# Conditioning vectors and bias rows of an eight-core transformer kernel: dot products on VectorE, broadcast rows by DMA, and another order of steps

**Profile.** The page is one execution under the profiler, slowest core; times in us unless marked ns, Lnnn a source line. Parts: engine busy times, 40 slices in busy tenths (PEclk is TensorE's granted clock), DMA queues, the critical chain, the costliest instruction groups (busy, mean ns, idle before and its releaser), DMA issues.

```text
span 264.1 us, 7026 instructions; the slowest of 8 cores (258.7 to 264.1 us)
## 1 busy us (share of the span) xinstructions
PE 233.4 (88%) x2825; PEld 160.6 (61%) x2825; DVE 142.3 (54%) x360; ACT 132.2 (50%) x199; POOL 75.0 (28%) x180
## 2 busy tenths in 40 slices
PE   7497789999999999989999799898885699988886
PEld 6337444555665588678787687766672233466655
DVE  4565999976572260523615464734553995054240
ACT  2245245576479434283587664646340067912541
POOL 6139422224221030221207524311182232020020
PEclk9999999999799995999999999999997757999999
DMA  5477505123010230330000000000051000000000
GB/s 132 133 175 188 155 3 140 53 55 95 8 49 1 62 100 2 75 98 0 0 2 0 1 0 2 2 2 2 1 159 53 1 1 3 3 0 2 0 2 20
DMA packets 10548, 11.81 MB, mean 45 GB/s; under 512 B 2196, under 2 KB 7557, under 8 KB 10518
## 3 DMA queue, kind: packets, MB, share of 16 engines
q10 hardware_dynamic: 3024, 5.93, 8.5%
q1 hardware_dynamic: 6310, 3.76, 5.6%
q0 software_dynamic: 1184, 1.68, 2.3%
HBM read 6.90 MB, written 0.13 MB: 27 GB/s over the span
## 4 chain that ended last, share of the span: by engine, by line
PE 59%; DVE 17%; ACT 9%; issue 8%; DMA 4%; POOL 2%; ACTq 0%; POOLq 0%; DVEq 0%
PE bank L1326 8%; DVE mx L993 7%; PE bank L1387 4%; PE bank L1299 3%; PE bank L1364 3%; PE bank L1338 3%; PE bank L1304 3%; PE bank L1265 2%; PE bank L1517 2%; PE bank L1268 2%; PE bank L1480 2%; PE bank L1417 2%; PE bank L1235 2%; PE bank L1311 2%; PE bank L1213 2%
## 5 line engine op out<-in xcount | busy, mean ns | idle before, releaser
L993 DVE TENSOR_REDUCE mx<-bank 128x2 f32<-128x1024 f32 x48 | 56.1, 1217 | 13.3 <-PE bank L1268 7.8
L746 ACT ACTIVATE pr<-bank 128x1024 f32<-128x1024 f32 x48 | 47.1, 1026 | 32.2 <-PE bank L1304 20.4
L591 POOL TENSOR_TENSOR rstd<-var,eps_pow 128x2 f32<-128x2 f32 (+1 forms) x17 | 11.1, 654 | 77.2 <-DVE var L953 77.2
L1517 PE MATMUL bank<-ones 128*128 128x128 f32 x182 | 27.8, 290 | 1.0 <-DVE mx L993 1.0
L1517 PEld LDWEIGHTS bank<-ones 128*128 128x128 f32 x182 | 24.3, 201 | 4.3 <-DVE mx L993 2.5
L1326 PE MATMUL bank<-pr,va 128*32 128x256 f32 x384 | 25.9, 397 | 0.2 <-ACT pr L746 0.2
L1006 DVE TENSOR_REDUCE xf<-bank 128x8 f32<-128x616 f32 x16 | 12.0, 793 | 24.4 <-PE bank L1343 18.5
L1030 DVE TENSOR_TENSOR x<-x,bank 128x128 f32<-128x128 f32 (+1 forms) x15 | 5.2, 349 | 26.6 <-PE bank L1508 13.9
L1326 PEld LDWEIGHTS bank<-pr,va 128*32 128x32 f32 x384 | 10.7, 113 | 10.2 <-issue 4.1
L720 ACT ACTIVATE xt<-bank,affine 128x256 f32<-128x256 f32 (+1 forms) x17 | 8.8, 527 | 12.5 <-DVE affine L867 7.5
L1364 PE MATMUL bank<-qx,kblk 32*77 32x128 f32 x320 | 11.8, 281 | 2.9 <-DVE xmtb L1013 1.6
(11 more groups left out here) (263 smaller groups left out, 489.9 us busy)
## 6 DMA issues: line engine op xcount, KB each, us to landing
held_last_w<-last_w ACTq DMA_DIRECT2D x4, 358.0 KB, 3.1
ks<-qp POOLq DMA_DIRECT2D x16, 64.0 KB, 2.4
ks<-qp SPq DMA_DIRECT2D x12, 64.0 KB, 2.9
qs<-qp SPq DMA_DIRECT2D x12, 64.0 KB, 2.5
held_late_w<-late_w ACTq DMA_DIRECT2D x2, 320.0 KB, 3.1
va<-setup_m ACTq DMA_DIRECT2D x2, 320.0 KB, 3.1
ks<-setup_o ACTq DMA_DIRECT2D x2, 298.5 KB, 3.0
qs<-qp POOLq DMA_DIRECT2D x9, 64.0 KB, 2.4
```

The lines of the kernel that those rows point to most:

```text
L746: act.activation(pr[:, at:at + 2, :], wide(k), ACT.Exp, scale=SCALE).then_inc(act_done, 1)
L993: dve.tensor_reduce(dst[:, :, g, qb], b[:, :, :], AX.X, ALU.max).then_inc(dve_done, 1)
L1517: pe.matmul(dummy[:, 0:P], ones[:, :], ones[:, :], start=True, stop=True)
```

**Starting point.**

| | us |
|---|---|
| median of 3 runs | 262.8 (262.54 to 263.46) |
| span of the profiled execution, slowest core | 264.1 |
| spans of the cores in it | 258.7 to 264.1 |
| PE, DVE, ACT, POOL busy | 233.4, 142.3, 132.2, 75.0 |
| instructions of PE, DVE, ACT, POOL | 2825, 360, 199, 180 |

**Task.**

```
mod  = cond @ adaLN_W + adaLN_b            # layer 0: 9 vectors of 128: shifts, scales, gates
ss   = silu(cond) @ Wss + bss              # layer 2: shift and scale of queries, of keys and values
c3   = silu(cond) @ W_mod + b_mod          # layer 3: 6 vectors: shifts, scales, gates
x    = ln(x) * (1 + scale) + shift         # a shift and a scale act per feature
x    = x + gate * (attn_out @ W + b)       # a gate acts per output feature
h    = silu([x, evidence, cond] @ e_w1[e] + e_b1[e])    # cond's part of it is one vector ("anchor")
g    = sigmoid(...)
x    = x + g * (sum_e prob_e * (h_e @ e_w2[e] + e_b2[e]) @ out_w + out_b)
```

**Modification.** Twelve of the fourteen shift and scale columns (all but the first two) and the seven anchor columns are no longer matmuls. The weight blocks are stored transposed, the conditioning vector is brought in once as a row on all partitions (and its silu), and VectorE computes each column by one multiply-and-add-up over 128 elements that writes its products over the weights. The five gates become two matmuls whose stationary side is the conditioning column spread wide, with 384 and 256 columns of weights; they come out spread over partitions, and biases are added from rows. All bias rows come by one DMA that writes them to all 128 partitions; value biases of layers 2 and 3 are added by ScalarE's bias in place of a matmul. The second expert weights are stored transposed, so their transposes on TensorE and ScalarE are gone. The bias of the experts and of the router becomes three products on VectorE and one matmul of 387 columns. MERGE and BANK_OF, the order of all steps and their banks, are new, and the 91 dummy matmuls of before become 109, otherwise distributed: 26 stand near the start (22 before) and 53 from the transposes that end layer 2 of the second lane to the first third of the last self attention (29 before).

```diff
+SUMS = ((3, 4, 6, 7), (9, 10, 11, 12), (13, 14, 16, 17))
+GATES = ((2, 5, 8), (15, 18))
 NLN = 9
-G_O0, G_CO, G_PR, G_MLP = 2, 5, 15, (8, 18)
...
-MODS_B = (("w_ada1", 7 * D), ("w_v0", D))
-SETUP_M = (("w_ssq", 2 * D), ("w_sskv", 2 * D), ("w_mod", 6 * D))
+MODS_B = (("w_sums0", 4 * D), ("w_gates0", 3 * D), ("w_v0", D))
+SETUP_M = (("w_sums1", 4 * D), ("w_sums2", 4 * D), ("w_gates1", 2 * D))
...
-    "bias_rows": ("pe", "dve"), "anchors": ("pe", "dve"), "e2_t": ("pe", "act"), "e2_out": ("pe", "act"), "e2_bias": ("pe", "dve"),
+    "sums": ("dve",), "anchors": ("dve",), "e2_prod": ("dve",), "e2_out": ("pe", "act"), "e2_bias": ("pe", "dve"),
...
-    return of(0, ("mods", 0), ("ident_bf",), ("prep",), ("mods", 1), ("gates", 0), ("mlp_gates", 0), ("mods", 2),
-              ("anchors",), ("e2_t", 0), ("e2_t", 1), ("e2_out", 0), ("e2_out", 1), ("bias_rows",), ("e2_bias",), ("values_clear",), ("gates", 1), ("mlp_gates", 1))
+    return of(0, ("mods",), ("ident_bf",), ("prep",), ("sums", 0), ("gates", 0), ("mlp_gates", 0), ("sums", 1), ("sums", 2), ("gates", 1),
+              ("anchors",), ("e2_out", 0), ("e2_out", 1), ("e2_prod",), ("values_clear",), ("e2_bias",), ("mlp_gates", 1))
...
 FILL_OF = (
-    "000000000d00000040005000000000000000000000000000000000000000000000000000000000000000000000000000000000000000000000000000"
-    "00000030000000000000000001000000000020001000000000120000000000000000000000000000003000000300000000000013000005200d000000"
-    "300001100000000100000000000000000000002021005201000000000000310130000200")
+    "00000000f003000503000000000000000000000000000000000000000000000000000000000000000000000000000000000000000000000000000000"
+    "000000000000000000000000011130000009000000000000000000000000000000000000000000000000000000000000000300920k00200070630010"
+    "0000000000000000000000000000000110007100000100000002000200000000")
...
-                sp.dma_start(rows[:, :], io["bias_rows"].rearrange("(a n) -> a n", a=1)).then_inc(loaded_rows, 16)
...
+                act.dma_start(cond_b[:, 0, :], io["cond_t"].rearrange("d a -> a d").to_broadcast([P, D])).then_inc(loaded_cond_b, 16)
                 act.wait_ge(loaded_cond, 16)
-                act.activation(cond[:, 1:2], cond[:, 0:1], ACT.Silu).then_inc(set_act, 1)
+                act.activation(cond[:, 1:2], cond[:, 0:1], ACT.Silu)
+                act.wait_ge(loaded_cond_b, 16)
+                act.activation(cond_b[:, 1, :], cond_b[:, 0, :], ACT.Silu).then_inc(set_act, 1)
...
+                    if name == "rows":
+                        act.dma_start(held[name], io["bias_rows"].rearrange("(a n) -> a n", a=1).to_broadcast([P, NROW * D + E])).then_inc(loaded_later[name], 16)
+                        return
...
-                def e2_t(k, s, i):
-                    act.wait_ge(pe_done, count("pe", k))
-                    m = (4, 2)[i]
-                    act.activation(w_e2t[:, 4 * i:4 * i + m, :], blocks(bank(k)[:, 0:m * P], m), ACT.Identity).then_inc(act_done, 1)
...
-                    act.activation(aot[s][:, i * P:(i + n_) * P], bank(k)[:, 0:n_ * P], ACT.Identity).then_inc(act_done, 1)
+                    c = VBIAS[a]
+                    kw = {} if c is None else {"bias": cols[:, c:c + 1]}
+                    act.activation(aot[s][:, i * P:(i + n_) * P], bank(k)[:, 0:n_ * P], ACT.Identity, **kw).then_inc(act_done, 1)
...
-                def mods(k, s, part):
+                    dve.tensor_tensor(prod[:, E * D:E * D + E], cond[:, 0:1].to_broadcast([P, E]), w_rt[:, 2, :], ALU.mult).then_inc(dve_done, 1)
+                def affine_of(n_, sh, sc):
+                    if n_ < 3:
+                        dve.tensor_scalar(affine[:, n_, 0:1], mod[:, sc:sc + 1], 1.0, cols[:, C_NW + n_:C_NW + n_ + 1], ALU.add, ALU.mult)
+                    else:
+                        dve.tensor_scalar(affine[:, n_, 0:1], mod[:, sc:sc + 1], 1.0, None, ALU.add)
+                    return dve.tensor_copy(affine[:, n_, 1:2], mod[:, sh:sh + 1])
+                def mods(k, s):
                     dve.wait_ge(loaded_mods, 16)
                     dve.wait_ge(pe_done, count("pe", k))
-                    first, last = ((0, 2), (2, 9), (9, NMOD))[part]
-                    ins = dve.tensor_tensor(mod[:, first:last], bank(k)[:, 0:last - first], mod_b[:, first:last], ALU.add)
+                    do(dve.tensor_tensor(mod[:, 0:2], bank(k)[:, 0:2], mod_b[:, 0:2], ALU.add))
+                    affine_of(0, 0, 1).then_inc(dve_done, 1)
+                def column(o, w_row, c, start):
+                    return dve.tensor_tensor_reduce(w_row, w_row, cond_b[:, c, :], 1.0, start, ALU.mult, ALU.add, o)
+                def sums(k, s, part):
+                    name = ("mods_b", "setup_m", "setup_m")[part]
+                    dve.wait_ge(loaded_mods, 16)
+                    dve.wait_ge(loaded_later[name], 16 * LOADS[name])
+                    if part == 0:
+                        dve.wait_ge(loaded_cond_b, 16)
+                    else:
+                        dve.wait_ge(set_act, 1)
+                    for i, m in enumerate(SUMS[part]):
+                        ins = column(mod[:, m:m + 1], w_sums[part][:, i, :], 0 if part == 0 else 1, mod_b[:, m:m + 1])
                     do(ins)
-                    if part < 2:
-                        for n_, (sh, sc) in (((0, (0, 1)),), ((1, (3, 4)), (2, (6, 7))))[part]:
-                            dve.tensor_scalar(affine[:, n_, 0:1], mod[:, sc:sc + 1], 1.0, cols[:, C_NW + n_:C_NW + n_ + 1], ALU.add, ALU.mult)
-                            ins = dve.tensor_copy(affine[:, n_, 1:2], mod[:, sh:sh + 1])
-                        if part == 0:
-                            ins.then_inc(dve_done, 1)
-                            return
+                    if part == 0:
                         for c in range(2):
                             dve.tensor_copy(affine[:, 3, c:c + 1], cols[:, C_GB + c:C_GB + c + 1])
                             dve.memset(affine[:, 6, c:c + 1], 1.0 - c)
+                    for of_ in (((1, 3, 4), (2, 6, 7)), ((4, 10, 9), (8, 12, 11)), ((5, 13, 14), (7, 16, 17)))[part]:
+                        ins = affine_of(*of_)
+                    ins.then_inc(dve_done, 1)
+                def gates(k, s, l):
+                    dve.wait_ge(loaded_later["rest_w"], 16 * LOADS["rest_w"])
+                    dve.wait_ge(loaded_later["rows"], 16)
+                    dve.wait_ge(pe_done, count("pe", k))
+                    n_ = len(GATES[l])
+                    do(dve.tensor_tensor(gate_row[l][:, :, :], blocks(bank(k)[:, 0:n_ * D], n_), row_of[:, R_GATE[l]:R_GATE[l] + n_, :], ALU.add))
+                    if l == 0:
+                        dve.tensor_tensor(g_o0[:, :], w_o0[:, :], gate_row[0][:, 0, :], ALU.mult)
+                        dve.tensor_tensor(g_co[:, :], w_co[:, :], gate_row[0][:, 1, :], ALU.mult).then_inc(dve_done, 1)
                     else:
-                        for n_, (sh, sc) in ((4, (10, 9)), (5, (13, 14)), (7, (16, 17)), (8, (12, 11))):
-                            dve.tensor_scalar(affine[:, n_, 0:1], mod[:, sc:sc + 1], 1.0, None, ALU.add)
-                            dve.tensor_copy(affine[:, n_, 1:2], mod[:, sh:sh + 1])
-                    g, m = G_MLP[part - 1], part - 1
-                    dve.tensor_scalar(mlp_b[:, m:m + 1], mod[:, g:g + 1], cols[:, C_B2 + m:C_B2 + m + 1], None, ALU.mult).then_inc(dve_done, 1)
-                def gates(k, s, l):
-                    dve.wait_ge(loaded_later["rest_w"], 16 * LOADS["rest_w"])
+                        dve.tensor_tensor(g_pr[:, :], w_pr3[:, :], gate_row[1][:, 0, :], ALU.mult)
+                        dve.tensor_tensor(g_bias[:, 0, :], row_of[:, R_PR3, :], gate_row[1][:, 0, :], ALU.mult).then_inc(dve_done, 1)
+                def mlp_gates(k, s, m):
+                    dve.wait_ge(loaded_later[("late_w", "last_w")[m]], 16 * LOADS[("late_w", "last_w")[m]])
+                    dve.wait_ge(dve_done, count("dve", (0, "gates", m)))
+                    g = gate_row[m][:, len(GATES[m]) - 1, :]
+                    dve.tensor_tensor(mlp_row[:, m, :], row_of[:, R_B2[m], :], g, ALU.mult)
+                    dve.tensor_tensor(w_m2[m], w_m2[m], g.rearrange("p (c d) -> p c d", c=1).to_broadcast([P, FC, D]), ALU.mult).then_inc(dve_done, 1)
+                def anchors(k, s):
+                    dve.wait_ge(loaded_later["setup_o"], 16 * LOADS["setup_o"])
+                    dve.wait_ge(loaded_mods, 16)
+                    dve.wait_ge(loaded_cond_b, 16)
+                    for i in range(7):
+                        ins = column(anchor[:, i:i + 1], w_anchor[:, i, :], 0, cols[:, C_E1 + i:C_E1 + i + 1])
+                    ins.then_inc(dve_done, 1)
+                def e2_prod(k, s):
+                    dve.wait_ge(loaded_later["setup_o"], 16 * LOADS["setup_o"])
+                    dve.wait_ge(loaded_mods, 16)
+                    for e in range(E):
```

(150 more changed lines are left out.)

51 lines of the change are left out of this document (29 added, 22 removed).

**Predicted.** The prediction took TensorE as the limit in the table steps, about 40 to 125 us. From 262.8 us it took 7 for fewer matmuls and added 1 for VectorE's products and 1 for dummies: 257.8 us, range 253.5 to 263.2.

**Effect.** The edit cost 1.2% of the run time.

The changed kernel is slower: 266.75 us (median of 4 runs, 266.22 to 267.57) against 263.13 us for the kernel before in 4 runs, three of them those shown above. The ratio is 1.0125, with a 95% interval of 1.0081 to 1.0168: 3.3 us more (the two medians lie 3.6 us apart). The forecast was 257.8 us, within 253.5 to 263.2.

A forecast was written before the change was run, and what follows sets the result against it.

The forecast's parts named there:

- TensorE as the limit, 7 us of gain: Table steps, 40 to 125 us: TensorE sets the pace; 51 small matmuls less, three wide ones more, about 9.8 us net, 7 counted.
- the forecast's price of 0.23 us: Table steps: each small matmul taken away was priced at 0.23 us of TensorE, 11.7 us for 51.
- VectorE's products, 1 us on the path: VectorE gains 5.5 us at 0.29 us a product; four columns in its full stretch before 40 us cost about 1 us.
- The dummies, 1 us of cost in the last self attention: 18 more dummies, about 4 us of TensorE, mostly in waits for maxima; they may keep the clock up; 1 us cost counted.
- The way to the other side: Strongest way to a slower kernel, 265 us: costly column products, or dummies ahead of real work in self attentions; slower 0.13.

**Why the prediction was wrong.**

The forecast was 5 us faster; the kernel became 3.3 us slower (ratio 1.0125). The main cause of the slowdown is the clock of TensorE in the last 20 us. The changed kernel has 15 dummy matmuls in its last steps where the one before has 23; on five of eight cores the granted clock was about 0.5, the 1.2 GHz level, in 250 to 254 us, and the bias matmul of the last MLP took 1.71 us instead of 0.86. From the last maximum of the last cross attention to the last addition to x these five cores took 20.3 to 21.6 us, the three at the full clock 18.2 us, the kernel before 17.6. With the dummies of the last steps put back as before, and nothing else, the kernel took 264.2 us instead of 266.75 (ratio to before 1.0030, 0.9998 to 1.0062), with a clock of 1.00 on all eight cores there. Of these 2.5 us some 1.6 are the clock, less what the dummies themselves take, and 1.0 is the last store, which landed later in the changed kernel and no longer did; whether that has to do with the dummies is open. The Trainium skill ("TensorE: Matmul & The Clock Gate", What's actually happening) says that "the default state is throttled, and activity releases the throttle"; the trace agrees, with its two levels of 0.50 and 1.00 and a clock that fell on five cores while TensorE waited for short operations of other engines and stayed up on all eight when dummies filled these waits; why three cores kept it without them is not shown. The remaining 0.8 us, which the interval does not part from nothing, and the missing gain come from the other steps of the forecast:

- **TensorE as the limit, 7 us of gain: wrong, and the largest error.** The forecast took a TensorE that is busy 20.00 of 20 us, and table matmuls that stand on the chain of waits, as proof that each removed microsecond shortens the kernel. With 38 of these matmuls left out of the kernel before and nothing added elsewhere, 8.7 us by the forecast's price of 0.23 us, the time fell by 0.55% (0.16 to 0.94%), 1.4 us. TensorE's busy time in 40 to 140 us fell by 6.3 us, and gaps took much of its place. The likely reason, which no run tests: two lanes of attention wait for maxima on VectorE and exponentials on ScalarE; a matmul that fills such a wait shows up on the chain, but without it the wait is there. In 40 to 60 us VectorE was busy 18.20 of 20 us in the kernel before, a second limit right under the first. The Trainium skill ("Perfetto Trace Analysis", Identifying the Most-Contended Engine) says that matmul busy share is not a good measure of how close TensorE is to its limit; the trace agrees, with 19.55 of 20 us busy on average and little to be had from it.
- **VectorE's products, 1 us on the path: undersized.** Their price was right: a product and its read-out follow each other every 0.27 us on the chain where 0.29 had been taken, and VectorE gained 4.8 us of busy time by them. But with the new operations put into the old order of steps, the kernel took 1.0048 of the time before with the products and 0.9950 without: they cost 2.6 us (1.2 to 4.0 by the two intervals; 1.4 by the two medians, 264.66 and 263.23 us, measured at different times). The forecast let only four of them fall where VectorE is full. In the kernel with them eight more stood at 67 to 70 us, among the maxima of the first self attentions, and 1.3 us of the loss was there at the last of these. In that order the new operations taken together lose 0.5% (0.13 to 0.83%): some 1.4 us from fewer matmuls do not pay for the products.
- **The dummies, 1 us of cost in the last self attention: the wrong place.** The forecast looked at where dummies were added, not at where they were taken away. Where they were added they did what they could: on core 7 the granted clock of 200 to 220 us rose from 0.61 to 1.00. It gained no time; VectorE's maxima filled the stretch as before (busy 17.21 of 20 us, 17.56 before): from the first maximum of the last self attention to its addition to x the median core took 32.9 us instead of 31.4. How much of these 1.5 us the dummies are and how much the new order was not tried.
- **The way to the other side** was named in part: the forecast's 265 us put the loss on costly products or on dummies ahead of real work at the low clock in the self attentions. The price of a product was normal, and the loss came from dummies that were missing behind the last attention.
- **The new order** was not priced as such. It starts the first maxima 3.4 us later; the selectors and the first four products now stand between the rotations and the last planes, and one operation of the selectors took 1.50 us there instead of 0.32. Moving the selectors ahead and the products behind brought the first maximum only 0.9 us forward, so most of the late start has another cause, which was not found. The time stayed at 266.45 us (1.0069 to 1.0209 of before), but the median core was 1.4 us sooner over four runs (261.6 instead of 263.0 us): part of a late start does reach the end. In the last steps the new order costs 0.6 us at the full clock (18.2 us against 17.7 us with the old tail put back, in 263.8 us).

**What to carry to other kernels.**

A busy TensorE and its small matmuls on the chain of waits are not a price list: before replacing such work, leave it out and time that, and do the same with the other engine's new work; here the first was worth 1.4 us of the 7 forecast and the second cost 2.6 where 1 was forecast. When dummy matmuls are moved, look first at the stages that lose some, and there at the granted clock of every core: 0.5 in a stretch of real matmuls on the path doubled their time (1.71 us instead of 0.86), while a full clock where VectorE was the limit gave nothing. And compare the cores of one execution: those that kept the clock priced its loss here without an edit.

**What the runs showed of the hardware.**

**A store that lands later.** In the changed kernel the last two stores took 2.1 to 2.6 us to land (mean of the two) on all eight cores, in the one before 1.6 us on all. The very last one, which ends the span, took 1.8 to 3.6 us, 3.6 on the slowest core. In the changed kernel a packet of instructions moves from 254 us on as well, on all eight cores; the DMA view of core 3 from there to the end (queue and kind: packets, MB, share of the 16 engines; then the two stores with KB each and us to landing):

```profile
q1 hardware_dynamic: 288, 0.13, 2.9%
q8 instruction: 1, 0.02, 0.4%
...
out<-x SPq DMA_DIRECT2D x2, 64.0 KB, 2.2
```

With the eight dummies of the tail put back, the stores took 1.5 or 1.6 us on all cores; four of them had no such packet from 254 us on, and on the other four it began 1.8 us or more before the first store was issued. With the new operations in the old order, two cores had it behind the stores and a landing time of 1.6 us, one had none, and five had it with them and 2.2 to 2.4 us. It is the same in all eight kernels of this case, 64 core traces: on the 23 cores where an instruction packet began between the issue of the first store and the usual landing of the second, a store took 2.4 to 3.6 us; on the other 41 both took 1.5 or 1.6. So the delay goes with a packet that meets the store; it was not tried by itself. By the Trainium skill ("Runtime: NRT & Kernel Launch", Instruction fetch mechanics) instructions come in 16 KiB blocks through a DMA queue of the sequencer; the packet of 0.02 MB fits that. If so, where such a block falls, and with it the mere number of instructions, moved the end by 1.0 us on the median core and 2.0 us on the slowest (4.4 us from the last addition to the end instead of 2.4).

**A VectorE operation beside a GpSimd clear.** The timeline of the changed kernel, core 7, on both engines (start, length, then the instruction):

```profile
23.12 1.50 DVE L864 TENSOR_SCALAR selb<-row4b 128x308 bf16<-128x308 f32 x1
```

```profile
23.37 1.08 POOL L539 MEMSET vac<- 128x1152 f32 x1
```

In the kernel before the same operation took 0.32 us, and no memset ran beside it. Here it ends just after the GpSimd memset that began within it, and it does so on all eight cores (1.50 or 1.51 us). With the selectors moved ahead in the changed kernel, it met no memset and took 0.32 us again, on all eight cores:

```profile
12.00 0.32 DVE L864 TENSOR_SCALAR selb<-row4b 128x308 bf16<-128x308 f32 x1
```

The kernel before has another such case, core 7:

```profile
146.25 1.68 DVE L1046 TENSOR_SCALAR nm<-m 128x2 f32<-128x2 f32 x1
```

```profile
146.53 1.38 POOL L537 MEMSET va<- 128x1536 f32 x1
```

It is a small operation that takes 0.17 us elsewhere in the same kernel, and it too ends just after the memset. Not every operation is held: a VectorE operation with two inputs of 128x256 took 0.42 us beside the 1.08 us memset of the kernel before, as it did without one. What parts the two kinds was not tried.
